# Attention batches with one projection in two parts, and a last batch finished in two halves

## The diff under test

In the loop: for batches that prepare a next one, each of the three transposes of the second pair alternates with a chunk of the projection of tile 3. The output transposes of four tiles are issued as two and two, one unit of scores and tanh apart. The projection of tile 0 of the batch after the next is issued as two chunks before and two after the `values` product of the third pair, and ScalarE takes that pair's exp ahead of the first two copies. At the end: the last exp precedes the copy of y, `halves` of the last unit precedes the weighing, TensorE gets 12, 12 and 6 transposes of the identity whose result nobody reads, and the work behind the last product is done in halves of two token tiles, in score banks and `acc` instead of the two shared banks, with half of the copies of the transposed output on VectorE, `attn` and `y` read straight from PSUM, and a store for each half.

```diff
-    return ([("pj", 2, c) for c in range(4)] * prep + [("tr", 1, k) for k in range(3)]
-            + [("pj", 3, c) for c in range(4)] * prep
+        return [("x1T", half) for half in range(2)]
+    turns = [("tr", 1, k) for k in range(3)]
+    if prep:
+        turns = [use for k in range(3) for use in (("tr", 1, k), ("pj", 3, k))] + [("pj", 3, 3)]
+    return ([("pj", 2, c) for c in range(4)] * prep + turns
...
+            for half in range(2):
+                tiles = slice(2 * half, 2 * half + 2)
+                wait(sp, res_done, T * (B - 1) + 2 * (half + 1))
+                sp.dma_start(out_t[B - 1][:, tiles], res[:, tiles]).then_inc(res_free, 16)
+            sp.wait_ge(res_free, 16 * (B + 2))
...
+            def last_warm(n):
+
+
+                wait(pe, tanh_done, UNITS * UN * B)
+                for _ in range(n):
+                    pe.transpose(score[0][:, 0, 0:P], ident[:], ident[:])
+
+            def last_transposes():
+                wait(pe, o_done, PAIRS * B)
+                for t in range(T):
+                    for c in range(4):
+                        mm = pe.transpose(score[t // 2][:, t % 2, c * P:(c + 1) * P], otok[:, t, c * P:(c + 1) * P],
+                                          ident[:])
+                    mm.then_inc(last_ot, 1)
+
+            def last_project(half):
+                for t in (2 * half, 2 * half + 1):
+                    wait(pe, last_oT[t % 2], half + 1)
+                    for c in range(4):
+                        mm = pe.matmul(acc[:, half, (t % 2) * P:(t % 2 + 1) * P], oT[:, t, c, :], w_out[:, c, :],
+                                       start=(c == 0), stop=(c == 3))
+                mm.then_inc(last_op, 1)
...
+            def last_mixing(half):
+                wait(pe, x1_done, T * (B - 1) + 2 * (half + 1))
+                wait(pe, *vacant(B, "x1T", half))
...
+                wait(pe, *copied(B, "x1T", half))
+                for n in range(2):
+                    t = 2 * half + n
+                    mm = pe.matmul(score[0][:, half, n * P:(n + 1) * P], x1T[:, t * P:(t + 1) * P], mix[:],
+                                   start=True, stop=True)
+                mm.then_inc(last_mix, 1)
...
@@ -440,9 +484,11 @@
                     if prep and i == 0:
                         project(nb, 2)
                     if post and i == 1:
-                        o_transposes(b, p)
-                    if ahead and i >= 2:
-                        project(b + 2, i - 2)
+                        o_transposes(b, p, (0, 1))
+                    if ahead and i == 2:
+                        project(b + 2, 0, (0, 1))
+                    if ahead and i == 3:
+                        project(b + 2, 1)
...
                     scores(b, i, 1, 1)
                     scores(b, i, 1, 2)
+                    if post and i == 1:
+                        o_transposes(b, p, (2, 3))
                     if i >= 1:
                         values(b, par, G * i - 1)
                     elif post:
@@ -457,9 +505,15 @@
                     else:
                         setup_mix2()
                     if i < 2:
-                        transposes(b, i + 1, par)
-                    if prep and i == 0:
-                        project(nb, 3)
+                        if prep and i == 0:
+                            for k in range(3):
+                                transposes(b, 1, par, (k,))
+                                project(nb, 3, (k,))
+                            project(nb, 3, (3,))
+                        else:
+                            transposes(b, i + 1, par)
+                    if ahead and i == 2:
+                        project(b + 2, 0, (2, 3))
                     if post and i == 1:
                         out_project(b)
                     if ahead and i == 1:
@@ -492,12 +546,16 @@
...
             batches(iteration)
+            last_warm(LAST_WARM)
             values(B - 1, 1, UN - 2)
+            last_warm(LAST_WARM)
             values(B - 1, 1, UN - 1)
-            o_transposes(B, B - 1)
-            out_project(B)
-            x1_transpose(B, B - 1)
-            mixing(B)
+            last_warm(LAST_WARM // 2)
+            last_transposes()
+            for half in range(2):
+                last_project(half)
+            for half in range(2):
+                last_mixing(half)
...
                     if post and i == 1:
-                        o_copy(b)
-                    if ahead and i >= 2:
-                        p_copy(b + 2, i - 2, par)
+                        o_copy(b, (0, 1))
+                    if ahead and i == 3:
+                        p_copy(b + 2, 1, par)
                     exp(b, G * i)
+                    if ahead and i == 2:
+                        p_copy(b + 2, 0, par, (0, 1))
...
                             setup_copies("x1T", mix)
                     tanh(b, G * i + 1, 1)
                     tanh(b, G * i + 1, 2)
+                    if post and i == 1:
+                        o_copy(b, (2, 3))
+                    if ahead and i == 2:
+                        p_copy(b + 2, 0, par, (2, 3))
                     if i < 2:
-                        t_copy(b, i + 1)
-                    if prep and i == 0:
-                        p_copy(nb, 3, 1 - par)
+                        if prep and i == 0:
+                            for k in range(3):
+                                t_copy(b, 1, (k,))
+                                p_copy(nb, 3, 1 - par, (k,))
+                            p_copy(nb, 3, 1 - par, (3,))
+                        else:
+                            t_copy(b, i + 1)
                     if post and i == 1:
...
                     if i == 3:
+                        if b == B - 1:
+                            exp(b, UN - 1)
                         if post:
                             y_copy(b, p)
                         else:
@@ -652,11 +727,13 @@
             act.wait_ge(gain_ready, 1)
             t_copy(0, 0)
             batches(iteration)
-            exp(B - 1, UN - 1)
-            o_copy(B)
-            attn_copy(B)
-            x1_copy(B)
-            y_copy(B, B - 1)
+            for t in (0, 2):
+                wait(act, last_ot, t + 1)
+                act.copy(oT[:, t].rearrange("p c n -> p (c n)"), score[t // 2][:, 0, :]).then_inc(last_oT[0], 1)
+            for half in range(2):
+                cols = slice(2 * half * P, 2 * (half + 1) * P)
+                wait(act, *written(B, "x1T", half))
+                act.copy(x1T[:, cols], bank_of(B, "x1T", half)[:, 0:2 * P]).then_inc(copied(B, "x1T", half)[0], 1)
 
 
...
+            def rstd_half(k, half):
+                st, mv, ve, rs = ln[k]
+                tiles = slice(2 * half, 2 * half + 2)
+                wait(gp, mv_done[k], T * (B - 1) + 2 * (half + 1))
+                gp.tensor_scalar(ve[:, tiles], mv[:, tiles, 1], 1.0, EPS_LN, ALU.mult, ALU.add).then_inc(ve_done[k], 1)
+                wait(gp, ve_done[k], B + half)
+                gp.tensor_tensor(rs[:, tiles], ve[:, tiles], minus_half[:, 0:2], ALU.pow).then_inc(rs_done[k], 1)
...
+            def stats_half(k, half, tile):
+                st, mv = ln[k][0], ln[k][1]
+                for t in (2 * half, 2 * half + 1):
+                    ve.bn_stats(st[:, t, :], tile(t)).then_inc(st_done[k], 1)
+                wait(ve, st_done[k], T * (B - 1) + 2 * (half + 1))
+                for t in (2 * half, 2 * half + 1):
+                    ve.bn_aggr(mv[:, t, :], st[:, t, :]).then_inc(mv_done[k], 1)
...
+            def last_residual(half):
+                wait(ve, rs_done[1], B + half)
...
+            def last_mix_out(half):
+                wait(ve, rs_done[2], B + half)
+                wait(ve, last_mix, half + 1)
...
             batches(iteration)
+            halves(B - 1, UN - 1)
+            weigh(B - 1, UN - 2, True)
             mix_out(B - 1, B - 2)
             y_stats(B - 2)
-            weigh(B - 1, UN - 2, True)
-            halves(B - 1, UN - 1)
+            weigh(B - 1, UN - 1, True)
             second_residual(B - 2)
-            weigh(B - 1, UN - 1, True)
-            out_stats(B, B - 1)
-            first_residual(B - 1)
-            x1_stats(B - 1)
-            mix_out(B, B - 1)
-            y_stats(B - 1)
-            second_residual(B - 1)
+            for t in (1, 3):
+                wait(ve, last_ot, t + 1)
+                ve.tensor_copy(oT[:, t].rearrange("p c n -> p (c n)"), score[t // 2][:, 1, :]).then_inc(last_oT[1], 1)
+            for half in range(2):
+                wait(ve, last_op, half + 1)
+                stats_half(1, half, lambda t: acc[:, half, (t % 2) * P:(t % 2 + 1) * P])
+            for half in range(2):
+                last_residual(half)
+                wait(ve, x1_done, T * (B - 1) + 2 * (half + 1))
+                stats_half(2, half, lambda t: x1[:, t, :])
+            for half in range(2):
+                last_mix_out(half)
+                wait(ve, y_done, T * (B - 1) + 2 * (half + 1))
```

(79 more changed lines are left out.)

## The program it belongs to

```python
def attention(x):                      # x: (8, 512, 128) after a layer norm
    x = rmsnorm(x) * norm_w
    q, k, v = x @ Wq, x @ Wkv[:, :512], x @ Wkv[:, 512:]    # 16 query heads, 8 key heads, 64 wide
    q, k = l2norm(q) * (q_gamma + 1) * 8, l2norm(k) * (k_gamma + 1) * 8
    sim = tanh(q k^T / 50) * 50 / 8    # per head
    attn = softmax(causal(sim))
    return (attn v, two query heads summed per key head) @ Wout

x = x + layernorm(attention(layernorm(x)))
x = x + layernorm(real(ifft(fft(layernorm(x)) @ w_freq)) + bias)   # one 128x128 matrix and a bias
```

## The kernel as it stood

| | before |
|---|---|
| time, median of 2 runs | 733.91 us (733.9 to 733.92) |
| the profiled execution's own time | 735.6 us |
| its span in the trace | 733.9 us |
| TensorE busy (matmul) | 638.9 us, 87% |
| VectorE busy | 523.3 us, 71% |
| ScalarE busy | 519.8 us, 71% |
| GpSimd busy | 231.0 us, 31% |
| mean granted TensorE clock | 0.946 |

### One profiled run, no edit

The page is one execution under the profiler, slowest core; times in us unless marked ns, Lnnn a source line. Parts: engine busy times, 40 slices in busy tenths (PEclk is TensorE's granted clock), DMA queues, the critical chain, the costliest instruction groups (busy, mean ns, idle before and its releaser), DMA issues.

```text
span 733.9 us, 15542 instructions
## 1 busy us (share of the span) xinstructions
PE 638.9 (87%) x6556; PEld 452.6 (62%) x6556; DVE 523.3 (71%) x956; ACT 519.8 (71%) x581; POOL 231.0 (31%) x321
## 2 busy tenths in 40 slices
PE   4838888999899998999899998999899989998862
PEld 2214565667666666667666666668665867676762
DVE  3564497868688777877768777876878777756733
ACT  1727787887878867887768867887788775767510
POOL 1020351134323424154413424154403442313401
PEclk9978899999999999999989999999999997999855
DMA  4000010000000100010000100010000100010010
GB/s 133 0 15 1 1 30 2 1 2 15 1 2 1 30 15 2 1 31 15 2 1 1 30 1 2 1 30 2 1 2 2 29 2 1 2 31 1 2 29 15
DMA packets 14432, 8.94 MB, mean 12 GB/s; under 512 B 657, under 2 KB 14106, under 8 KB 14362
## 3 DMA queue, kind: packets, MB, share of 16 engines
q1 hardware_dynamic: 14362, 7.94, 3.8%
HBM read 5.84 MB, written 2.10 MB: 11 GB/s over the span
## 4 chain that ended last, share of the span: by engine, by line
PE 57%; ACT 25%; DVE 9%; issue 4%; POOL 2%; DMA 1%; SPq 0%; POOLq 0%; ACTq 0%; DVEq 0%
PE bank L296 15%; PE score L323 13%; ACT prob L589 8%; PE acc L355 8%; ACT prob L582 8%; PE acc L348 5%; PE acc L350 5%; ACT sq L569 5%; PE bank L375 4%; PE bank L307 4%; DVE p_lo L884 2%; ACT kT L538 2%; PE bank L364 2%; DVE p_hi L882 2%; POOL prob L719 1%
## 5 line engine op out<-in xcount | busy, mean ns | idle before, releaser
L719 POOL TENSOR_SCALAR_AFFINE_SELECT prob<-prob 128x256 f32<-128x256 f32 (+1 forms) x192 | 91.4, 505 | 410.8 <-ACT prob L589 410.8
L582 ACT ACTIVATE prob<-score 128x768 f32<-128x768 f32 (+1 forms) x192 | 161.3, 881 | 66.8 <-PE score L323 64.2
L323 PE MATMUL score<-qT,kT 64*128 64x512 f32 (+3 forms) x1024 | 167.6, 455 | 3.7 <-issue 2.3
L348 PE MATMUL acc<-vs,p_hi 128*128 128x65 f16 x896 | 133.8, 197 | 24.9 <-DVE og L895 17.7
L589 ACT ACTIVATE prob<-prob,exp_bias 128x2560 f32<-128x2560 f32 x64 | 155.2, 2425 | 0.0
L355 PE MATMUL acc<-vs,prob 128*128 128x65 f32 x768 | 141.4, 295 | 0.0
L296 PE MATMUL bank<-w_c,xT 128*128 128x512 f32 x256 | 128.7, 648 | 14.3 <-ACT vf L528 6.9
L350 PE MATMUL acc<-vs,p_hi 128*128 128x64 f16 x896 | 133.3, 198 | 0.0
L884 DVE TENSOR_TENSOR p_lo<-prob,p_hi 128x1792 f16<-128x1792 f32 x64 | 131.6, 2056 | 2.2
L350 PE MATMUL acc<-vs,p_lo 128*128 128x64 f16 x896 | 133.0, 197 | 0.0
L348 PE MATMUL acc<-vs,p_lo 128*128 128x65 f16 x896 | 132.7, 196 | 0.0
(11 more groups left out here) (111 smaller groups left out, 772.3 us busy)
## 6 DMA issues: line engine op xcount, KB each, us to landing
xin<-in_L_attn_tokens_dram SPq DMA_DIRECT2D x8, 256.0 KB, 2.9
xres<-in_L_attn_tokens_dram SPq DMA_DIRECT2D x8, 256.0 KB, 3.1
out_dram<-res SPq DMA_DIRECT2D x8, 256.0 KB, 2.4
prob<-in_L_attn_Wkv_dram SPq DMA_DIRECT2D x1, 512.0 KB, 4.8
prob<-in_L_attn_Wq_dram SPq DMA_DIRECT2D x1, 512.0 KB, 5.9
w_out<-in_L_attn_Wout_dram SPq DMA_DIRECT2D x1, 256.0 KB
late<-dft_dram SPq DMA_DIRECT2D x1, 192.0 KB
late<-n_L_ffn_w_freq_real_dram SPq DMA_DIRECT2D x1, 64.0 KB
```

The source lines that it names most:

```text
L323: mm = pe.matmul(s[:, h, at:at + N - j * P], kT[i % 2][rows, j * P:(j + 1) * P], qT[i % 2][rows, g, j * P:N], start=True, stop=True)
L348: pe.matmul(o, pr[k % 2][:, at:at + P], vs16[par][:, j, head, 0:DH + 1], start=(j == 0 and part == 0), stop=False)
L582: act.activation(prob[q % 3][:, at:at + 2 * w].rearrange("p (g n) -> p g n", g=2), score[(UNITS * k + u) % 2][:, :, 0:w], ACT.Tanh).then_i ...
L719: gp.affine_select(out=blk, in_=blk, compare_op=ALU.is_ge, fill=0.0, base=0, pattern=[[0, 2], [0, 2], [1, P]] if n == 1 else [[0, 2], [1, P]],
```

## A guess before measuring

TensorE was taken to bound the loop (about 75 of a batch's 80 us are matmuls), and the end to be a chain. Counting 13 of 22 us in the loop and 14 of 15 to 17 at the end gave 707 us, range 698 to 718.

## Measured

The edit saved 6.3% of the run time.

| | before | after |
|---|---|---|
| time, median | 733.84 us (10 runs, 730.5 to 735.9) | 685.8 us (11 runs, 685.2 to 692.2) |
| ratio after / before | | 0.9368 (0.9338 to 0.9397) |
| span of the profiled execution | 733.9 us | 684.1 us (its own time 685.8 us) |
| mean granted TensorE clock | 0.946 | 0.985 |

A forecast was written before the change was run, and what follows sets the result against it.

The forecast's parts named there:

- two discounts: Whole kernel: 22 us of loop gains counted as 13, and 15 to 17 us at the end counted as 14.
- The wait for the weighing: Loop, six batches: moving exp ahead of projection copies starts the split some 3 us earlier, winning 1.6 us each, 10 us.
- The output transposes in two parts: Loop: issuing output transposes two and two frees nearly all of their 6.6 us wait for ScalarE in two shared banks.
- The alternation of transposes and projection chunks: Loop: alternating a pair's transposes with projection chunks wins a third of the 16.8 us wait for kT's copy, say 5.
- The discount from 22 us to 13 for ScalarE's order: Loop: only 13 of 22 us counted, since ScalarE's order moves too and the sum of squares precedes the next tanh.
- The end, 15 to 17 us, counted as 14: Kernel's end: shorter idle, full clock and a shorter final chain sum to 15 to 17 us; 14 counted for short steps' fixed part.
- Between the last two products: End: moving the split ahead removes about 2.4 us of TensorE's 4.14 us idle before the last product.
- The clock stayed full through both: End: if dummy transposes keep the clock up, the last two products, 6 us each, give back 5 us together.
- The steps behind the last weighing: End: last weighing to store falls from 24.3 us to 15 to 17, with three copies off the path and overlapping half-size steps.

## Afterwards

### Why the prediction missed: the clock in the loop

The prediction was faster by 27 us, 707 us; measured were 48 us, 685.8. The direction was right, the size wrong. Two causes of about equal size make the outcome. The first is one wait of TensorE in each of six batches: 2.0 us before the product of the fourth pair, because the exp that feeds it stood behind four projection copies on ScalarE. It cost its own 1.9 us, 11 us in all, and, in some batches, the clock besides: behind it TensorE ran at 1.2 GHz for 3.4 or 6.8 us. With the split projection alone in the kernel before the time fell by 18 us; with the projection put back as one piece in the changed kernel it rose from 685.8 to 710.1 us. With the wait merely filled by useless transposes the clock stayed full through the loop and the profiled loop became 10.5 us shorter. The second cause is the end of the kernel, 17.7 us; with the new end alone the kernel took 715.2 us.

**The clock in the loop was left out of the sum. This is the step that failed.** The prediction counted only what the waits themselves last. In the trace of before, 24 us of batches 2, 3, 5 and 6 ran at half clock, and 7 us of batch 0; by the lengths of the batches they cost 1.6, 3.2, 1.6, 4.2 and 2.6 us, 13 in all. All but batch 0's begin within about a microsecond of the end of the wait for the weighing. The granted clock was on the page: the drops of 6.8 and 10.2 us show as an 8 and a 7 in its row of tenths, while a 9 hid those of 3.4 us in a slice of 18. Of the 13 us, 6.4 are the change's doing, those of batches 2, 3 and 5. In batch 6 nothing was projected ahead and its wait of 2.6 us is still there, so its 4.2 us are luck as far as is shown: three of eleven runs of the changed kernel took 690.6 to 692.2 us with a mean clock of 0.977 instead of 0.985. None of them has a trace, but the trace of the changed kernel without its dummies, with the same wait in batch 6, shows there a drop that costs 4.2 us. Batch 0's drop began during a wait for kT of 3.3 us, which occurs without a drop in two other variants; that it is gone is not shown to be the change's doing. The Trainium skill, in TensorE: Matmul & The Clock Gate, section Terms, puts the penalty at the time at the lower clock times the share of the pulses withheld, one half here. This trace agrees roughly: 10.2 us cost 4.2, 6.8 cost 3.2, 3.4 cost 1.6.

Without its two discounts, 22 us to 13 in the loop and 15 to 17 to 14 at the end, the prediction's terms sum to 37 to 39 us, still 9 to 11 short of the 48 measured; the clock's 13 us, less the 4 that the alternation of transposes and projection chunks did not give, are that remainder. The other terms one by one:

**The wait for the weighing, 1.6 us per batch, 10 us: right.** 1.9 us in each of six batches, 11.3 us.

**The output transposes in two parts, nearly all of 6.6 us: right.** With them put back in one piece each batch took 1.0 us more.

**The alternation of transposes and projection chunks, 5 us: wrong.** It gave 0.1 us per batch, 0.6 us in all. The wait for kT falls by 0.5 us per batch (1.7 to 1.2), but a wait of 0.2 us for the copy of qk is new and the busy time of the projections rises from 15.1 to 15.6 us; why they take that longer was not tested.

**The discount from 22 us to 13 for ScalarE's order: wrong.** Three edits gave 11.3 + 6 + 0.6 = 18 us. The sum of squares now lies between the late copies and the next tanh, as feared, but in the trace of a batch TensorE has no wait for tanh before or after. Of the 9 us taken off, 4.4 happen to cover what the alternation did not give, which is luck and not the reason named; the rest was taken off for nothing.

**The end, 15 to 17 us, counted as 14: the terms were right and the discount wrong.** 17.7 us. Between the last two products lie 1.5 us, filled by dummies, instead of 4.1: 2.6 us less, where 2.4 were forecast. The clock stayed full through both, which took 3.3 us each instead of 5.6 and 6.0: 4.9 us, where 5 were forecast. The steps behind the last weighing took 15.4 us instead of 24.3, 9 us less, where 7 to 9 were forecast. These are 16.4 us; the rest is the output transposes' wait in this batch, 0.9, and 0.4 behind the issue of the last store. Without the dummies the end took 6.1 us more. A wait of 2.1 us was enough to lose the clock even with the split moved ahead. The Trainium skill says in TensorE: Matmul & The Clock Gate, section Part 4: PE-mode transpose, that the full clock does not engage for transposes in TensorE's transpose mode. Here fp32 transposes of the identity (calls of `pe.transpose`, matmuls in the trace's rows), in a stretch where TensorE would else be idle, kept it at 1.00 both in the loop and at the end; for this kernel the measurement decides.

So 17.9 us of waits in the loop, about 13 of clock, 17.7 at the end and 1 before the first exp, which is scatter, make up the 49.8 us between the two traces.

### What to carry to other kernels

Ask of every idle stretch of TensorE of some 2 us not only what it lasts but what the clock does behind it, in windows of a few microseconds, not only in the page's slices; here the clock cost 13 us in the loop and the waits 18. Batches of the same work that differ in length (80.2, 81.8, 83.4 us) are the sign. If such a wait can't be removed, filling it with dummy transposes gave the clock part back here (10.5 us); if it can, look first at which engine's order, not its load, holds the operand back.

### What the runs showed of the hardware

A wait of 2.0 us of TensorE between stretches of dense matmuls was followed by 3.4 or 6.8 us at 1.2 GHz in some batches and by nothing in others with identical timing (10 of 18 such waits in three traces), and which batches changed from kernel to kernel (2, 3 and 5 in the kernel before; 2, 3 and 4 in the changed one with the projection in one piece; 0, 1, 2 and 4 in the kernel before with the new end). The kernel before, timed many times, scattered from 730.5 to 740.5 us. Fourteen 128x128 fp32 transposes of the identity held the clock across the same wait. At the end of the kernel, the pow of 4 columns on GpSimd took 1.01 us before and that of 2 columns 0.69 after; in the loop the 4 columns took 1.0 us in some places and 2.8 in others, which was not followed up.
